# Preparing the second attention layer inside the last expert steps, and computing its gate's logits once a batch with the gate stationary

**Profiler page.** The page is one execution under the profiler, slowest core; times in us unless marked ns, Lnnn a source line. Parts: engine busy times, 40 slices in busy tenths (PEclk is TensorE's granted clock), DMA queues, the critical chain, the costliest instruction groups (busy, mean ns, idle before and its releaser), DMA issues. The chain is left out here.

```text
span 3365.4 us, 52939 instructions
## 1 busy us (share of the span) xinstructions
PE 3114.8 (93%) x17906; PEld 2492.0 (74%) x17906; DVE 2117.4 (63%) x3699; ACT 1373.0 (41%) x2532; POOL 1124.8 (33%) x1050
## 2 busy tenths in 40 slices
PE   7999989999999995798898988989979999999997
PEld 6778768888888885555556655566558888888886
DVE  5766657745555553778777787777747745555553
ACT  2433423333344332446454364543623333344332
POOL 2111110016777674221302213022110015777775
PEclk9999989999999998999999999999989999999999
DMA  2220132234544543224233242332332233444453
GB/s 73 66 68 32 51 113 94 93 101 88 118 95 96 115 100 75 76 66 129 74 107 112 67 126 75 106 114 67 115 111 94 93 110 85 100 102 108 96 117 46
DMA packets 246935, 309.00 MB, mean 92 GB/s; under 512 B 21056, under 2 KB 204864, under 8 KB 246848
## 3 DMA queue, kind: packets, MB, share of 16 engines
q1 hardware_dynamic: 197696, 240.72, 22.5%
q0 software_dynamic: 49152, 67.14, 11.8%
HBM read 173.57 MB, written 117.44 MB: 86 GB/s over the span
## 5 line engine op out<-in xcount | busy, mean ns | idle before, releaser
L1136 ACT ACTIVATE f_act_out<-f_bank_g 128x512 f32<-128x512 f32 x384 | 229.3, 597 | 911.2 <-PE f_bank_g L94 911.2
L1284 DVE TENSOR_TENSOR f_h<-f_bank_u,f_act_out 128x512 f32<-128x512 f32 x384 | 265.3, 691 | 383.9 <-ACT f_act_out L1136 174.9
L94 PE MATMUL f_bank_o<-f_w_high,f_h_high 128*128 128x256 f32 x1536 | 432.3, 281 | 5.8 <-DVE f_h_low L1289 5.8
L94 PE MATMUL f_bank_o<-f_w_low,f_h_high 128*128 128x256 f32 x1536 | 431.4, 281 | 0.0
L94 PE MATMUL f_bank_o<-f_w_high,f_h_low 128*128 128x256 f32 x1536 | 431.3, 281 | 0.0
L94 PE MATMUL f_bank_g<-f_xt_high,f_w_high 128*128 128x512 f32 x768 | 312.2, 406 | 14.0 <-DVE f_w_low L998 9.8
L2021 DVE TENSOR_REDUCE b_row_shift<-b_bank_s 128x1 f32<-128x1024 f32 x256 | 310.5, 1213 | 21.6 <-PE b_bank_s L1840 20.5
L1730 ACT ACTIVATE b_prob<-b_bank_s,b_row_shift 128x1024 f32<-128x1024 f32 x256 | 284.6, 1112 | 75.5 <-DVE b_row_shift L2021 75.3
L94 PE MATMUL f_bank_g<-f_xt_high,f_w_low 128*128 128x512 f32 x768 | 301.0, 392 | 0.0
L94 PE MATMUL f_bank_u<-f_xt_high,f_w_low 128*128 128x512 f32 x768 | 300.7, 391 | 0.0
L94 PE MATMUL f_bank_u<-f_xt_high,f_w_high 128*128 128x512 f32 x768 | 300.5, 391 | 0.0
(11 more groups left out here) (230 smaller groups left out, 6692.8 us busy)
## 6 DMA issues: line engine op xcount, KB each, us to landing
prob_blocks<-b_blocks_t SPq DMA_DIRECT2D x64, 512.0 KB, 2.7
b_prob_t<-prob_blocks SPq DMA_DIRECT2D x192, 128.0 KB, 2.9
f_tok<-xn SPq DMA_DIRECT2D x32, 512.0 KB, 4.5
f_res<-x SPq DMA_DIRECT2D x32, 512.0 KB, 3.9
f_raw<-in_L_ffn_Wg SPq DMA_DIRECT2D x32, 512.0 KB, 4.3
f_raw<-in_L_ffn_Wu SPq DMA_DIRECT2D x32, 512.0 KB, 5.5
f_raw<-in_L_ffn_Wd SPq DMA_DIRECT2D x32, 512.0 KB, 7.5
a_x<-in_x SPq DMA_DIRECT2D x8, 1024.0 KB, 5.6
```

The source lines that it names most:

```text
L94: ins = pe.matmul(out, a(k), b(k), start=(first and n == 0), stop=(last and n == total - 1))
L1136: act.activation(act_out[:, f % 2, :], g_bank[f % 2][:, :], ACT.Gelu).then_inc(gelu_done[f % 2], 1)
L1284: dve.tensor_tensor(h[:, f % 2, :], u_bank[f % 2][:, :], act_out[:, f % 2, :], ALU.mult)\
```

**Timings so far.**

| What | Value |
| --- | --- |
| median of 3 runs | 3367.17 us (3362.16 to 3367.79) |
| the profiled execution | 3367.72 us, span 3365.4 us |
| TensorE matmuls busy | 3114.8 us, 93% of the span |
| VectorE busy | 2117.4 us, 63% |
| ScalarE busy | 1373.0 us, 41% |
| GpSimd busy | 1124.8 us, 33% |
| mean granted TensorE clock | 0.979 |

**Reference program.**

```python
# attention B: 4 heads of 64
q = (x @ Wq + bq).reshape(B, T, H, HD).transpose(0, 2, 1, 3)   # k and v alike
base = jax.nn.sigmoid(nrope_freq[0]) * SDT_L + MIN_L * BASE_FREQUENCY
q_spatial = _nrope(q_spatial.reshape(B * H, T, half), base, rng).reshape(B, H, T, half)  # k alike
score = jnp.einsum('bhqd,bhkd->bhqk', q, k) / jnp.sqrt(jnp.float32(HD))
attn = jax.nn.softmax(score, axis=-1)
out = jnp.einsum('bhqk,bhkd->bhqd', attn, v).transpose(0, 2, 1, 3).reshape(B, T, E) @ Wo + bo
# experts: 16 experts, capacity 128 tokens of a batch
logits = jnp.einsum('bsd,ed->bse', hidden_states, gate_w)
scores = jax.nn.softmax(logits, axis=-1).transpose(0, 2, 1)
topk_w, topk_idx = jax.lax.top_k(scores, cap)
h = jax.nn.gelu(g, approximate=False) * u          # g, u: gathered tokens times Wg, Wu
eo = jnp.einsum('becf,edf->becd', h, Wd) * topk_w[..., None]
flat = flat.at[flat_idx].add(eo.reshape(-1, d))
```

**Patch.** A new object holds what attention B needs at its start; its tensors live across the first expert layer. In that layer SyncE issues B's loads behind the last expert's weights, ScalarE and VectorE split the weights and compute the base and the angles in the last steps, GpSimd raises the base to its powers, and the load of batch 0 of x2 waits for the first scatter of the last expert's first half alone. VectorE takes the statistics of these rows ahead of the last step's weighing and normalizes them behind it. The last scatter (four DMAs) is issued in B's block, and B waits for all scatters where it first writes the buffer that they read. In B the turned rows are written over the normalized rows in place, once these are stored; the logits of a whole batch come from sixteen matmuls with 32 columns of the gate stationary, and are turned back in one step.

```diff
...
@@ -934,7 +944,10 @@
         h = sb("h", [P, 2, BANK])
         h_high = sb("h_high", [P, 2, FB, BANK], F32R)
         h_low = sb("h_low", [P, 2, FB, BANK], F32R)
-        res = sb("res", [P, 2, TH, D])
+        if entry is None:
+            res = sb("res", [P, 2, TH, D])
+        else:
+            res = entry.room[:, 0:TH, :].rearrange("p (h t) (c d) -> p h (t c) d", h=2, d=D)
...
         at = sb("at", [P, CAP])
         start = sb("start", [P, 1])
         weight = sb("weight", [P, B, E])
-        token = sb("token", [P, B, E], U32)
         take_from = sb("take_from", [P, 2, TH], U32)
-        add_to = sb("add_to", [P, 2, TH], U32)
+        if entry is None:
+            token, add_to = sb("token", [P, B, E], U32), sb("add_to", [P, 2, TH], U32)
+        else:
+            token, add_to = entry.token, entry.add_to
         g_bank = [bank(f"g{n}") for n in range(2)]
...
@@ -1060,6 +1074,26 @@
                 store(GROUPS - 2 + p, p, B - 1)
             with sp.Fori(2, E) as e:
                 expert(e)
+            if entry is not None:
+                entry.sp_weights(sp)
+                sp.wait_ge(entry.first_scattered, 16)
+                entry.f.sp_load(sp, 0)
+        def scatter(pool, n, e, p, first_apart=False):
+            for half in range(2):
+                pool.wait_ge(stored[half], 16 * B)
+            for c in range(2):
+                pool.wait_ge(o_taken[c], n + 1)
+            pool.sem_inc(passed, 1)
+            pool.tensor_copy(add_to[:, p, :].unsqueeze(2), token[:, TH * p:TH * p + TH, bass.ds(e, 1)])\
+                .then_inc(add_set[p], 1)
+            pool.wait_ge(add_set[p], e + 1)
+            pool.sem_inc(passed, 1)
+            for t in range(TH):
+                done = entry.first_scattered if first_apart and t == 0 else scattered[p]
+                pool.indirect_dma_start(
+                    out=acc, out_offset=bass.IndirectOffsetOnAxis(ap=add_to[:, p, t:t + 1], axis=0),
+                    in_=res[:, p, t, :], in_offset=None, compute_op=ALU.add).then_inc(done, 16)
         @block.gpsimd
...
@@ -1109,15 +1128,21 @@
                     if p == 0:
                         for piece in range(PIECES // 2):
                             piece_low(pool, e + 2, j // 2, piece)
-                scatter(n, e, p)
+                if entry is None or not isinstance(q, int) or j < 2:
+                    scatter(pool, n, e, p)
             with pool.Fori(0, E // 2 - 1) as q:
                 for j in range(4):
                     step(q, j, True)
             for j in range(4):
                 step(E // 2 - 1, j, False)
-            for p in range(2):
-                pool.wait_ge(scattered[p], 16 * TH * E)
+            if entry is None:
+                for p in range(2):
+                    pool.wait_ge(scattered[p], 16 * TH * E)
+            else:
+                entry.pool_tables(pool)
+                scatter(pool, GROUPS + 2 * E - 2, E - 1, 0, first_apart=True)
+                entry.f.pool_rstd(pool, 0)
         @block.scalar
...
-                step(GROUPS + 4 * q + j, j % 2, j < 3, (2 * q + 2, 0) if j < 2 else None)
+                prepare = entry is not None and j == 2
+                step(GROUPS + 4 * q + j, j % 2, j < 3, (2 * q + 2, 0) if j < 2 else None,
+                     third=(lambda c: entry.act_weights(act, c)) if prepare else None)
+                if prepare:
+                    entry.act_base(act)
+            if entry is not None:
+                entry.act_angles(act)
         @block.tensor
...
@@ -1396,8 +1430,19 @@
                 for j in range(4):
                     routed(q, j)
             for j in range(4):
-                routed(E // 2 - 1, j, last=j == 3)
+                prepare = entry is not None and j == 3
+                routed(E // 2 - 1, j, last=j == 3, third=(lambda c: entry.dve_weights(dve, c)) if prepare else None)
+                if entry is not None and j == 2:
+                    entry.dve_base(dve)
+            if entry is not None:
+                entry.f.dve_stats(dve, 0, range(T))
+                entry.f.dve_mean(dve, 0)
             weigh(GROUPS + 2 * E - 1, 1, E - 1)
+            if entry is not None:
+                entry.f.dve_norm(dve, 0, range(T))
+                entry.dve_tables(dve)
+        return lambda pool: scatter(pool, GROUPS + 2 * E - 1, E - 1, 1)
...
+class EntryB:
...
+    def __init__(self, nc, ctx, first_scattered, x_in, w_q, w_k, w_v, b_q, b_k, b_v, w_o, b_o, freq, position, exponent,
+                 x_out, xn_out, ident, gate, scores):
+        self.f = f = Frame(nc, ctx, "b", x_in, x_out, xn_out, ident, gate, scores, one_norm=True)
+        sb, sem = f.sb, f.sem
+        self.given = w_q, w_k, w_v, b_q, b_k, b_v, w_o, b_o, freq, position, exponent
+        self.w_high = sb("w_high", [P, KD, QK + D], F32R)
+        self.w_low = sb("w_low", [P, KD, QK + D], F32R)
+        self.w_out = sb("w_out", [P, KD, D])
+        self.bias_in = sb("bias_in", [P, QK + D])
+        self.cos = sb("cos", [P, T, Q4])
+        self.sin = sb("sin", [P, T, Q4])
+        self.shift = sb("row_shift", [P, G])
+        self.total = sb("row_total", [P, G])
+        self.share = sb("row_share", [P, G])
+        self.token = sb("token", [P, B, E], U32)
+        self.add_to = sb("add_to", [P, 2, TH], U32)
+        self.room = sb("room", [P, T, BANK])
+        spare = self.room[:, TH:T, :].rearrange("p j q -> p (j q)")
+        self.raw = spare[:, 0:KD * (QK + D)].rearrange("p (k c) -> p k c", k=KD)
+        self.angle = [spare[:, KD * (QK + D) + T * Q4 * n:KD * (QK + D) + T * Q4 * (n + 1)]
+                      .rearrange("p (t e) -> p t e", e=Q4) for n in range(4)]
+        self.freq_b = self.shift[:, 4:5]
+        self.base = [self.shift[:, n:n + 1] for n in range(4)]
+        self.position_b = self.total[:, 0:T]
+        self.exponent_b = self.share[:, 0:Q4]
+        self.inverse = self.share[:, Q4:2 * Q4]
+        self.first_scattered = first_scattered
+        self.w_loaded, self.w_high_ready, self.w_ready = sem("w_loaded"), sem("w_high_ready"), sem("w_ready")
+        self.angle_step, self.tables_ready = sem("angle_step"), sem("tables_ready")
...
+    def sp_weights(self, sp):
+        w_q, w_k, w_v, b_q, b_k, b_v, w_o, b_o, freq, position, exponent = self.given
+        w_loaded = self.w_loaded
+        for n, w in enumerate((w_q, w_k, w_v)):
+            sp.dma_start(self.raw[:, :, n * D:(n + 1) * D], w.rearrange("(k p) c -> p k c", p=P)).then_inc(w_loaded, 16)
+        for n, b in enumerate((b_q, b_k, b_v)):
+            sp.dma_start(self.bias_in[:, n * D:(n + 1) * D], spread(b)).then_inc(w_loaded, 16)
+        sp.dma_start(self.w_out[:, :, :], w_o.rearrange("(k p) c -> p k c", p=P)).then_inc(w_loaded, 16)
+        sp.dma_start(self.f.bias_out[:, :], spread(b_o)).then_inc(w_loaded, 16)
+        sp.dma_start(self.freq_b, spread(freq)).then_inc(w_loaded, 16)
+        sp.dma_start(self.position_b, position).then_inc(w_loaded, 16)
+        sp.dma_start(self.exponent_b, exponent).then_inc(w_loaded, 16)
...
+    def act_weights(self, act, c):
+        raw, bias_in, w_high_ready = self.raw, self.bias_in, self.w_high_ready
+        if c == 0:
+            act.wait_ge(self.w_loaded, LOADS)
+            act.activation(raw[:, :, 0:D], raw[:, :, 0:D], ACT.Copy, scale=HD ** -0.5).then_inc(w_high_ready, 1)
+        elif c == 1:
+            act.activation(bias_in[:, 0:D], bias_in[:, 0:D], ACT.Copy, scale=HD ** -0.5).then_inc(w_high_ready, 1)
+        else:
+            act.wait_ge(w_high_ready, 2)
+            act.activation(self.w_high[:, :, :], raw, ACT.Copy).then_inc(w_high_ready, 1)
+    def act_base(self, act):
+        act.activation(self.base[0], self.freq_b, ACT.Exp, scale=-1.0).then_inc(self.angle_step, 1)
+    def dve_base(self, dve):
+        base, angle_step = self.base, self.angle_step
+        dve.wait_ge(angle_step, 1)
+        dve.tensor_scalar(base[1], base[0], 1.0, None, ALU.add).then_inc(angle_step, 1)
+        dve.wait_ge(angle_step, 2)
+        dve.reciprocal(base[2], base[1]).then_inc(angle_step, 1)
+        dve.wait_ge(angle_step, 3)
+        dve.tensor_scalar(base[3], base[2], BASE_SPAN, BASE_MIN, ALU.mult, ALU.add).then_inc(angle_step, 1)
+    def pool_tables(self, pool):
+        f = self.f
+        pool.memset(f.minus_half[:, :], -0.5).then_inc(f.half_set, 1)
+        pool.wait_ge(f.half_set, 1)
+        pool.wait_ge(self.w_loaded, LOADS)
+        pool.wait_ge(self.angle_step, 4)
+        pool.tensor_tensor(self.inverse, self.base[3].to_broadcast([P, Q4]), self.exponent_b, ALU.pow)\
+            .then_inc(self.angle_step, 1)
+    def dve_weights(self, dve, c):
+        angle, angle_step = self.angle, self.angle_step
+        if c == 0:
+            dve.wait_ge(self.w_high_ready, 3)
+            dve.tensor_tensor(self.w_low[:, :, :], self.raw, high(self.w_high[:, :, :]), ALU.subtract)\
+                .then_inc(self.w_ready, 1)
+        elif c == 1:
+            dve.wait_ge(angle_step, 5)
```

(147 more changed lines are left out.)

85 lines of the change are left out of this document (18 added, 67 removed).

**Effect.** The edit saved 1.3% of the run time.

The changed kernel takes 3321.59 us (median of 4 runs, 3319.6 to 3326.84) against 3366.64 us of the kernel before on the same chip: the ratio is 0.9871, with a 95% interval of 0.9854 to 0.9888, about 43 us less by the ratio and 45 us by the medians. The profiled execution has a span of 3321.3 us, 44.1 us less.

A forecast was written before the change was run, and what follows sets the result against it. TensorE bounds the kernel at both places changed, except in the 34.93 us gap before B, where it is idle. 25 - 1 + 21 = 45 us less, about 3322 us, between 3310 and 3342, 0.94 chance of faster.

The forecast's parts named there:

- The gap: TensorE's idle time between the first expert layer and B, 34.93 us: batch 0 turned at about 1324 instead of 1349.5, 25 us less.
- the landing of the first scatter: Last expert's first scatter, issued at about 1300.6 us: estimated 5 us to land, ahead of the 6.3 us load of x2.
- the last weighing: End of the experts: VectorE reaches it at about 1316 us, 2 us later than TensorE's end at 1314.5; it takes 1.8 us.
- the end of the block: Before TensorE turns batch 0 in B: about 3 us, an estimate, after weighing, norm and tables.
- The added work in the last expert steps: ScalarE's and VectorE's additions in the last two expert steps fall mostly into their idle time; 1 us taken off.
- The gate: B's logits and turn back: 3.4 us less per batch in 7 of 8 batches, most of it counting, 21 us less.
- The slower way: Tensors kept across experts slow 4608 large gate and up matmuls by 15 ns each: 69 us, ending at 3391; chance of slower 0.04.

**Why the prediction was right, and where its terms were off.**

The kernel became about 45 us faster (3321.59 against 3366.64 us), and 3322 us had been forecast. The main cause is twofold, and each half was measured by itself. First, TensorE's idle time between the first expert layer and attention B fell from 34.9 us to 4.6 us, as the weights, the tables and the rows of batch 0 were ready when the experts' block ended and the last scatter no longer had to land before it; with this alone the kernel took 3347.0 us. Second, B's steps lost TensorE work for the gate, 19.3 us of time from the first scores to the last; with this alone it took 3349.6 us, both against 3367.5 us of the kernel before. In the profiled executions the two alone save 20.1 and 23.6 us of span, together 43.7 us, and both at once save 44.1 us. That this fits so closely is in part luck, as attention A, which nothing edits, was 5.3, 3.8 and 2.5 us longer in these three than in the kernel before. The medians add up less well, 20.5 and 17.9 us alone against 45.1 us together; the missing 6.7 us are within the intervals, each of which is nearly 6 us to either side.

- **The gap, forecast 25 us less: right in kind, too small in size; it lost 30.4 us.** The forecast left 9.9 us of the 34.9 us, and 4.6 us were left. It let VectorE be late: 5 us for the landing of the first scatter, then the load, so that it would reach the last weighing 2 us after TensorE's end. In the trace the load was issued 2.2 us after the scatter's issue ended and landed within 5.8 us, and the statistics were over 2.4 us before TensorE's end. So the first half of the weighing, 0.84 us of the 1.8 us put down for it, also ran ahead of that end. And 3 us were put down for the end of the block, where the next block's first matmul started 0.5 us after VectorE's last instruction. With only the rows' load, statistics and norm put back into B's block the gap was 15.0 us and the kernel took 3334.8 us, so the rows are 10.4 us of the gap's 30.4 us, and the scatter's landing with the weights and tables 20.0 us. By the traces, 14.2 us of these are the last scatter and the end of the block, and 5.7 us the weights. In the kernel before, they stood one behind the other: the block began at 1330.6 us, 6.7 us after the last scatter's issue ended, the weights' loads let ScalarE start at 1343.7 us, and their split ended at 1348.0 us, while the rows' deviations had been ready at 1342.6 us.

- **The added work in the last expert steps, forecast 1 us: it cost 1.8 us, in a wait that the forecast did not have.** The forecast looked at ScalarE and VectorE and was right that their new work falls into idle time: from VectorE's first product in the step before the last to TensorE's last matmul 32.32 us passed before and 32.34 us after. ScalarE's two extra table loads (1.28 us each) made one activation late, and the next one still waited 4.9 us for TensorE. But in the stretch in which B's weights are loaded, TensorE waited once for the gathered rows of the next routed step: 1.8 us in the kernel after, 1.6 to 2.5 us in the three others that prepare B early, and never in the two that do not. The DMA engines were busy for 0.85 of these 20 us instead of 0.64. That the early loads delay the gather is argued from this and not shown by a run of its own. The stage as a whole hides it: the experts up to their last matmul took 862.7 us instead of 861.7 us, and between 858.7 and 864.4 us in the four other profiles.

- **The gate, forecast 21 us less: right.** The time of one tile's logits (0.62 us), eight times a batch, against 1.07 us and 0.44 us for the whole batch was taken as TensorE's saving of 24 us, of which most would show. The steps got 19.3 us shorter, and 23.4 us with the gate changed alone. That it is in the main TensorE's work and not the eight handoffs through one PSUM bank was shown by putting only that work back, in slots that exist anyway and without a copy or a wait: the steps grew by 27.7 us and the kernel took 3348.6 us. The new gate's own 10.6 us were still in that kernel, so about 17 us of the saving, an estimate, are the work. TensorE's busy time grew there by 29.0 us for 56 tiles, 0.52 us each: a group of 0.62 us in the timeline overlaps its neighbours, and about 0.1 us of it is not to be had. The saving was smaller than the freed 21.7 us of work by 2.4 us of new idle time; the waits for the exponential grew from 58.6 to 68.0 us, while the wait of the first tile's turn and some others went away. With the bare work put back they were still 67.5 us, so it is the new order of the slots that they come with. The Trainium skill, in TensorEngine Tiling (Array Packing), section Performance Considerations, says to swap the stationary and the streaming operand and use column tiling where the free dimension of the streaming one is small, up to four ways at 32 columns. The trace agrees: sixteen records of 0.38 us each, with 32 columns stationary and 256 moving, lie within 1.07 us, where sixteen records of 0.38 us with 128 columns stationary and 256 moving (the last output projection of B) take 3.72 us, both at a granted clock of 1.00.

- **The slower way, large matmuls slowed by moved buffers, did not happen in the experts.** Their gate matmuls stayed at 406 ns. In B there is a small loss that the forecast did not have: with the early preparation in the kernel the steps were 2.2 us longer than without it under the old gate and 4.1 us under the new one, and the matmuls of 256 columns in B's projections took 281 to 282 ns in the four kernels with it and 277 to 278 ns in the two without. Whether the moved buffers are the cause is not shown.

- **The total is nearer than its terms.** The gap gave 5.4 us more than forecast, and the way from B's first turn to the first scores 2.1 us more. This was offset by 1.7 us less from the gate's steps and by stages that the forecast left alone: attention A 2.5 us longer, the second expert layer 1.0 us, and B's end 3.2 us. That 0.4 us lie between forecast and median is luck at that size. Attention A took between 452.8 and 458.4 us in six profiles though nothing in it was edited. TensorE's idle time in it was 56.2 to 57.8 us in all six; its busy time for the same matmuls was 395.4 and 395.7 us in the two shortest and 398.6 to 401.4 us in the four others, and the granted clock from 25 to 50 us was 1.00 in the two and 0.93 in the four. So that spread lies in the speed of TensorE's own matmuls and goes with its clock, and so do the 2.1 us at B's start and 2.8 us of the 3.2 us at its end.

**What to carry to other kernels.**

At a border between two stages, write down which chain of waits ends last, and then what stands next behind it: here, with the weights, the tables and the last scatter out of the way, the rows alone still held a gap of 15.0 us, and only when they too were ready under the last matmuls did it fall to 4.6 us. Look at what early loads run beside: TensorE waited 1.8 us for a gather there. Where a matmul has few moving columns and a full stationary tile, swap the operands and batch it, if TensorE is what the steps wait for; the cheapest test for that is to put the bare work back without its waits, and to count what the new form costs against it. Price such work by the growth of the busy time and not by the length of its rows, which overlap.

**What the runs showed of the hardware.**

The stretch from B's first turn to its first scores took either 28.8 us or 30.6 to 30.9 us, and the cause was TensorE's granted clock, not the length of the idle time before it. With the same gap of 4.56 us, the first projections ran at 2.4 GHz in the kernel after (steps of 0.23 us for 512 columns) and at 1.2 GHz in the kernel with the gate's work put back (0.43 us at first); with a gap of 35.3 us, the gate-alone kernel had the fast ones, and the kernel before, with 34.9 us, the slow ones. TensorE's windows view of these first 4 us, of the kernel after and of the one with the work put back, has the granted clock behind the number of records:

```profile
1327.00:1331.00 4.00, 3.98 (x17) 1.00 0.59 67
...
1326.20:1330.40 4.20, 4.20 (x10) 0.50 0.57 63
```

In the kernels after and with the gate alone the clock had risen during the turn before (0.63 and 0.67 over its 4.4 us, against 0.50 in the four others), in the four others it rose about 4 us into the projections. Two projections in the timeline of the gate-alone kernel:

```profile
1354.99 0.47 PE L94 MATMUL b_bank_s<-b_w_high,b_xt_high 128*128 128x512 f32 x1 [1.08 <-DVE b_xt_low L293]
1355.77 0.40 PE L94 MATMUL b_bank_s<-b_w_high,b_xt_high 128*128 128x512 f32 x1
```

and of the kernel before:

```profile
1353.87 0.77 PE L94 MATMUL b_bank_s<-b_w_high,b_xt_high 128*128 128x512 f32 x1 [0.76 <-DVE b_xt_low L292]
1355.28 0.63 PE L94 MATMUL b_bank_s<-b_w_high,b_xt_high 128*128 128x512 f32 x1
```

Three matmuls lie from one line to the next of each pair, 0.78 us against 1.41 us. The last batch's logits show the same: 4.05 to 4.18 us at a granted clock of 0.86 to 0.90 in three kernels and 6.85 us at 0.50 in the three others, each behind an idle time of 7.0 to 7.4 us and the turn of the rows. The two lines of the kernel after in its timeline:

```profile
2429.39 3.65 PE L440 MATMUL b_bank_s<-ident,b_xn 128*128 128x128 f32 x16 [7.36 <-DVE b_xn L365]
2432.83 6.85 PE L447 MATMUL b_bank_s<-gate,b_prob 128*128 128x16 f32 x32
```

The Trainium skill, in TensorE: Matmul & The Clock Gate, section What's actually happening, says that the gate's observation is free-running and that the point at which the clock rises therefore varies from run to run. In these six profiles 2 us here and 3 us there came and went with no edit to explain them, and up to 6 us in attention A. They agree with it in kind and not in size: it puts the variation at 0.5 us to either side, and here the rise came over 4 us apart. A difference of a few us between two profiles says nothing about a change by itself; look first whether the busy time of matmuls that were not edited moved with it.
